# Last layer of a four-layer graph network: the order of transposes, shared-bank work and products in each TensorE step

## What was changed

In each step of TensorE in the last layer the block of transposes moves behind the block that uses psB (or, in step 2, makes the score product). The products stay last. No instruction is added or taken away, no wait has another value, and the programs of the other engines stay as they are.

```diff
@@ -629,18 +629,6 @@
                 b, p = k.b, k.p
                 for r in steps:
                     s = b * NT + r
-                    if k.prev and r == 0 or k.cur and r >= 1:
-                        tile = (r - 1) % NT
-                        pe.wait_ge(A["exp_done"], s)
-                        for half in range(2):
-                            if k.prev or r >= 2:
-                                pe.wait_ge(A["pt_done"], s * 2 - 3 + half)
-                            for m in range(HT):
-                                blk = half * HT + m
-                                tr = nc.tensor.transpose(psT[half][:, m * P:(m + 1) * P],
-                                                         T[:, tile % 4, blk * P:(blk + 1) * P], ident[:])
-                            tr.then_inc(A["tr_done"], 1)
-
                     if k.prev and r == 0:
                         pe.wait_ge(A["ot_done"], b * 4 - 2)
                         if k.nxt:
@@ -687,6 +675,18 @@
                         pe.wait_ge(A["hn_ok"], b * 3 + 6)
                         x_back(p, 0)
 
+                    if k.prev and r == 0 or k.cur and r >= 1:
+                        tile = (r - 1) % NT
+                        pe.wait_ge(A["exp_done"], s)
+                        for half in range(2):
+                            if k.prev or r >= 2:
+                                pe.wait_ge(A["pt_done"], s * 2 - 3 + half)
+                            for m in range(HT):
+                                blk = half * HT + m
+                                tr = nc.tensor.transpose(psT[half][:, m * P:(m + 1) * P],
+                                                         T[:, tile % 4, blk * P:(blk + 1) * P], ident[:])
+                            tr.then_inc(A["tr_done"], 1)
+
                     if k.cur and r >= 3 or k.prev and r <= 2:
                         u = (r - 3) % NT
                         pair, part = u // 2, u % 2
```

## The program it belongs to

```python
Wh = jnp.einsum('bnf,fo->bno', h, W)
s1 = Wh @ a1
s2 = Wh @ a2
e = s1[:, :, None] + s2[:, None, :]
e = jnp.where(e >= 0, e, ALPHA * e)
e = jnp.where(adj_matrix[None] == 0, -jnp.inf, e)
attention = jax.nn.softmax(e, axis=-1)
h_prime = jnp.einsum('bij,bjo->bio', attention, Wh)
...
x = _layernorm(x + _L3_gnn_ref(x, adj, L3_gnn_W, L3_gnn_a), axis=-1)
```

## Baseline

| what | value |
|---|---|
| median of 3 runs | 796.71 us (796.15 to 797.25) |
| the profiled execution's own time | 796.08 us |
| its span in the trace | 794.3 us |
| PE busy over the span | 752.1 us (95%) |
| DVE busy over the span | 616.9 us (78%) |
| ACT busy over the span | 571.0 us (72%) |
| PE busy from 640 to 740 us | 98.1 of 100 us |
| DVE busy from 640 to 740 us | 95.7 of 100 us |
| ACT busy from 640 to 740 us | 88.9 of 100 us |
| one batch of the last layer | 27.1 us |

### One profiled run, no edit

The page is one execution under the profiler, slowest core; times in us unless marked ns, Lnnn a source line. Parts: engine busy times, 40 slices in busy tenths (PEclk is TensorE's granted clock), DMA queues, the critical chain, the costliest instruction groups (busy, mean ns, idle before and its releaser), DMA issues.

```text
span 794.3 us, 13225 instructions
## 1 busy us (share of the span) xinstructions
PE 752.1 (95%) x3654; PEld 558.1 (70%) x3654; DVE 616.9 (78%) x1587; ACT 571.0 (72%) x1245; POOL 242.3 (30%) x295
## 2 busy tenths in 40 slices
PE   6799999999999999999997889999899999999986
PEld 4566666767666667888545567667698888888875
DVE  3667787778777866777787978653899999999995
ACT  6868786877778684665763953561699998989884
POOL 0100000000000010000202652192458786878661
PEclk9999999999999999999999999999999999999999
DMA  8630110101000000000000000010000110110001
GB/s 291 223 106 1 54 54 0 53 0 53 0 26 26 1 0 1 0 0 1 0 1 0 0 2 1 1 53 28 27 1 14 52 44 14 53 40 27 14 28 40
DMA packets 22990, 26.44 MB, mean 33 GB/s; under 512 B 1184, under 2 KB 18848, under 8 KB 22944
## 3 DMA queue, kind: packets, MB, share of 16 engines
q1 hardware_dynamic: 22944, 25.90, 9.6%
HBM read 17.50 MB, written 4.19 MB: 27 GB/s over the span
## 4 chain that ended last, share of the span: by engine, by line
PE 37%; DVE 11%; ACT 7%; issue 5%; POOL 1%; DVEq 0%; ACTq 0%; POOLq 0%
PE psO L707 8%; PE psS L1142 7%; PE psS L1227 6%; PE psT L640 4%; PE psS L1173 3%; ACT H L1344 2%; DVE arena L829 2%; DVE arena L822 2%; ACT arena L1346 1%; PE psS L666 1%; PE psB L624 1%; PE psT L1152 1%; ACT arena L788 1%; ACT arena L730 1%; DVE bnst L1551 1%
## 5 line engine op out<-in xcount | busy, mean ns | idle before, releaser
L355 PE MATMUL psO<-arena 128*128 128x512 f32 x256 | 120.2, 593 | 0.0
L707 PE MATMUL psO<-arena 128*128 128x256 f32 x480 | 113.6, 380 | 0.7 <-ACT arena L756 0.7
L471 ACT COPY arena<-psT 128x512 f32<-128x512 f32 x128 | 68.7, 589 | 54.9 <-PE psT L339 54.7
L707 PEld LDWEIGHTS psO<-arena 128*128 128x128 f32 x480 | 87.1, 190 | 13.3 <-issue 3.8
L829 DVE CUSTOM_DVE_ANT_0 arena<-arena,G 128x1024 f32<-128x1024 f32 x64 | 95.0, 1484 | 0.0
L1003 POOL TENSOR_SCALAR negmax<-rowmax 128x1 f32<-128x1 f32 x64 | 12.7, 199 | 268.2 <-DVE rowmax L551 268.2
L545 DVE SCALAR_TENSOR_TENSOR arena<-psS,G 128x1024 f32<-128x1024 f32 x64 | 77.8, 1216 | 20.1 <-PE psS L306 19.3
L551 DVE CUSTOM_DVE_ANT_0 arena<-psS,arena 128x1024 f32<-128x1024 f32 x64 | 78.4, 1225 | 11.2 <-DVE arena L545 8.6
L730 ACT ACTIVATE arena<-arena,negmax 128x1024 f32<-128x1024 f32 x64 | 75.3, 1177 | 16.0 <-DVE negmax L829 15.8
L476 ACT ACTIVATE arena<-arena,negmax 128x1024 f32<-128x1024 f32 x64 | 74.4, 1163 | 2.9 <-POOL negmax L1003 2.9
L640 PE MATMUL psT<-ident,arena 128*128 128x128 f32 x512 | 67.4, 275 | 6.0 <-ACT arena L788 3.9
(11 more groups left out here) (201 smaller groups left out, 1513.9 us busy)
## 6 DMA issues: line engine op xcount, KB each, us to landing
arena<-xt_dram SPq DMA_DIRECT2D x8, 512.0 KB, 4.5
X<-adj_dram SPq DMA_DIRECT2D x4, 1024.0 KB, 10.8
X<-adjt_dram SPq DMA_DIRECT2D x4, 1024.0 KB, 8.2
X<-x_dram SPq DMA_DIRECT2D x8, 512.0 KB, 3.8
arena<-X SPq DMA_DIRECT2D x8, 512.0 KB, 2.9
out_dram<-arena SPq DMA_DIRECT2D x15, 256.0 KB, 2.3
out_dram<-arena SPq DMA_DIRECT2D x2, 128.0 KB, 1.8
wl2S<-wl_dram SPq DMA_DIRECT2D x1, 192.0 KB, 9.1
```

Of the source, the lines that this page charges most:

```text
L355: mm = nc.tensor.matmul(psO[:], hN[:, q, m, 0:C], PT[:, hq, m, :], start=(m == 0), stop=(m == NT - 1))
L707: mm = nc.tensor.matmul(o, hN[:, q, m, 0:C], PT[:, pair // 2, m, pair % 2 * 2 * P:(pair % 2 + 1) * 2 * P], start=(m == 0), stop=(m == NT - 1))
```

## Forecast, written ahead of the run

The prediction took TensorE, VectorE and ScalarE as nearly full at once, with bank and transposes forming a loop between two full engines. A net 1.1 us over about 7 batches, 7.7 us, gave 804.5 us, range 799 to 811.

## Timing with the edit

Change in run time: +0.51%.

The changed kernel takes 800.28 us (median of 5 runs, 799.40 to 801.44) against 796.28 us for the kernel before (5 runs, 795.72 to 797.25): ratio 1.0051, 95% interval 1.0038 to 1.0063. It is slower by 4.0 us, about half of the 7.8 us that were forecast, though inside the range.

A forecast was written before the change was run, and what follows sets the result against it.

The forecast's parts named there:

- The bank's users come before their bank is free: Last layer's TensorE steps: the wait for the shared bank moves ahead of the transposes; 0.8 us lost in step 5.
- Step 1 as the source of the loss: Step 1: TensorE waits for the bank until 677.6, transposes come after its use, products start about 1.1 us later.
- A net 1.1 us per batch: Whole batch of the last layer: losses don't simply add; net taken as 1.1 us, the size of step 1's loss.
- The number of batches: Last layer: the net loss per batch was counted over about 7 batches, 7.7 us in all.
- Step 2: Step 2: the 1.88 us score product stands before the transposes, so ScalarE gets them later and idles; no loss given.
- The strongest other side: Last layer: VectorE sets pace, bank work fills about 0.4 us idle in each of 6 batches; 794.3 us; faster 6%.

## Looking back

### Why the prediction was right in direction and twice too large

**The main cause of the measured 4.0 us.** In the new order TensorE and ScalarE wait for each other around the shared bank, and that loop takes 27.7 to 27.8 us per batch where VectorE had set a pace of 27.2 us. About 0.6 us per batch, over five batches 3.0 us, with 0.6 us more in the last ones, makes up the loss. The number that shows it: with about 1.2 us of VectorE's work per batch left out, the kernel before fell by 6.6 us (27.20 to 26.33 us per batch) and the changed kernel by only 2.3 us (27.83 to 27.73). In that last run ScalarE waited 11.4 us for TensorE in four batches and TensorE 2.7 us for ScalarE, and the trace has no wait of either for VectorE or GpSimd.

**Gross loss less slack.** The same pair gives the size of both terms. Without VectorE's limit the new order costs 27.73 - 26.33 = 1.40 us per batch and 8.2 us in all. The old order already lost 27.20 - 26.33 = 0.87 us of each batch because TensorE had to wait for VectorE's pace, by way of ScalarE: in its four middle batches ScalarE waited 5.5 us for VectorE's scores, and TensorE 1.5 us for ScalarE to free the bank in step 1. The new waits first use up that slack, and only what is left over is seen.

**The bank's users come before their bank is free.** The prediction said that the transposes used to run while ScalarE emptied the bank, and that TensorE would now stand idle there. That was right. In one batch of each trace the bank was free 5.70 us after the products of step 2 had started in the kernel before and 5.71 us after in the changed one. TensorE used to do its transposes of step 4 in that time; now it waits 0.59 us there, and the products of step 4 come 0.82 us late; those of steps 5 and 0 come 0.22 and 0.24 us late.

**Step 1 as the source of the loss.** The prediction read 1.1 us from step 1, where the transposes filled a 1.5 us wait for the bank. This is the step of it that failed. Most of that wait was itself the slack: in the kernel before, the products of step 1 started 3.96 us after those of step 0, though the work between needs 3.04 us. A TensorE that has already lost 1.28 us in steps 4, 5 and 0 reaches step 1 late, and there the changed kernel is 0.66 us shorter (3.30 us; 3.30 to 3.72 in four batches), not 1.1 us longer. With the new order in step 1 alone the batch grew from 27.20 to 27.54 us and the kernel took 1.5 us more, where the read 1.1 us per batch would have given 6 to 8 us.

**A net 1.1 us per batch.** The term of the sum that was mis-sized is this one: 0.63 us per batch was measured. The prediction named the reason ("a TensorE that is already late finds the bank free") and the share of time that VectorE was busy, 18.9 to 19.6 of 20 us, but priced neither. It took the size of one gross loss for the net. Setting the slack of step 1 (3.96 - 3.04 = 0.92 us) against the other steps as the prediction priced them (0.8 us in step 5, 0.6 in step 4, 0.6 in step 0) would not have mended it: 2.0 - 0.92 is 1.1 us again. These prices were too large together, since a TensorE that is late by 0.82 us in step 4 loses only 0.22 in step 5 and 0.24 in step 0. With the old order kept in step 4 alone, step 5 did lose 0.87 us, about what the prediction had read for it.

**The number of batches.** About 7 were taken. Five full batches carried 3.04 us, the first 0.08 us and all that came behind them 0.6 us. That was a smaller error.

**Step 2.** The prediction said that ScalarE would get the transposes later and idle. It does: 0.90 us for them and 1.09 us for the products, against 1.25 us for the products before. But TensorE's steps 2 and 3 are as long as before (4.32 and 3.28 us), and ScalarE frees the bank for step 4 no later after the products of step 2 (5.71 against 5.70 us). This idle time cost nothing.

**The strongest other side.** VectorE sets the pace, and the bank's work fills idle time ahead of the transposes, 794.3 us. VectorE did set the pace of the kernel before, and that is half of the answer. It didn't stay so, and the bank's work didn't fill idle time: in step 1 of one batch of the changed kernel it waited 0.47 us for ScalarE itself.

**What was ruled out.** That one step holds the loss: with the new order in step 4 alone the batch took 27.34 us and the kernel a ratio of 1.0010 (0.9998 to 1.0022), and with it everywhere but in step 4 the batch took 27.66 us, step 5 having grown to 4.24 us. No single step holds the loss; the waits move from one step to the next. That the loss reaches the end through VectorE's wait for GpSimd's residual addition (5.8 us in four batches of the changed kernel): with that wait taken away in both orders, the changed and the old order still took 27.72 and 27.06 us per batch, and were 4.8 us apart. That the clock differs: TensorE's granted clock was 1.00 in the four middle batches of every run.

**What stays open.** Why step 1 alone costs 0.34 us per batch, though TensorE has its own slack to make up for it. In that trace ScalarE waits longer for products and VectorE waits 4.6 us for GpSimd's addition; which of the two carries the 0.34 us wasn't tried. Open too is why the kernel before, with VectorE's wait for that addition taken away, gained 2.9 us.

### What to carry to other kernels

A loss that is read from one step is a gross loss. Before it is multiplied by the number of rounds, find the engine that sets the pace (the one without gaps), measure how long the changed engine waits in a round anyway, and subtract that. In this kernel the place with the longest wait in the old trace was where the slack sat, and so the place where a new loss elsewhere was given back. When two engines hand a shared buffer to and fro, look at what starts the other engine's release of it, and put as much work as there is between that start and the next use. Here ScalarE copies the bank out only after it has copied that step's transposes, so the transposes start its work. In the kernel before, the bank's use, the products and the next step's transposes came between them and the next use of the bank (4.16 us from the transposes of step 3, at 684.17 us, to the bank's use in step 4, at 688.33), and ScalarE let go of the bank after 4.0 us. With the transposes moved behind the bank's use only the products were left, and TensorE stood ready 2.8 us after it had started the transposes, while ScalarE let go of the bank after 3.3 us. The first order hid 1.4 us per batch in this way, of which only 0.6 showed, as a third engine was nearly as slow.

### What the hardware showed that was not expected

VectorE's row reduction (line 829, 128x1024, two inputs) is not of one length. Its mean in the four middle batches was 1589 ns before and 1325 ns after, with the same code. In the kernel before, one starts just after the first of two operations of GpSimd, which the timeline merges:

```profile
688.45 3.19 POOL L1095 TENSOR_SCALAR arena<-spare,arena 128x1024 f32<-128x1024 f32 x2 [0.57 <-ACT arena L762]
688.68 1.96 DVE L829 CUSTOM_DVE_ANT_0 arena<-arena,G 128x1024 f32<-128x1024 f32 x1
```

Asked for one by one, the two GpSimd operations take 1.12 us (to 689.57) and 2.08 us (689.55 to 691.63). The reduction ends at 690.64, about 1.1 us behind the first of them, and the second ends 1.0 us behind the reduction. At one such place in the changed kernel GpSimd starts later than VectorE, and it is GpSimd's addition (1.27 us where it starts first) that is stretched:

```profile
695.52 1.22 DVE L829 CUSTOM_DVE_ANT_0 arena<-arena,G 128x1024 f32<-128x1024 f32 x1
...
696.06 1.82 POOL L1075 TENSOR_TENSOR arena<-arena,X 128x512 f32<-128x512 f32 x1 [0.60 <-ACT arena L740]
```

The sums fit one waiting for the other to end: 695.52 + 1.22 = 696.74, and the addition ends 1.14 us after that. So VectorE's 9.1 us of new idle time in four batches (4.7 to 13.8 us) cost less than they look: its reductions became 8.5 us shorter in the same batches (50.9 to 42.4 us). The Trainium skill says in "SBUF — State Buffer", section "SBUF: two separate sides", that VectorE with two inputs in SBUF and a GpSimd operation that reads SBUF share a pair of ports, which the one that starts first holds for its whole instruction. This case's traces agree: 1.96 us for the reduction behind GpSimd, 1.22 us ahead of it.
